# Moving the rounding of one weight quarter into the next item, and one GpSimd subtraction behind VectorE

**Profile.** How to read it: one execution, slowest core, us unless ns; L and a number is a source line. 1 busy time by engine, 2 the same in 40 slices (tenths; PEclk the granted TensorE clock), 3 DMA queues, 4 the chain that set the end, 5 groups by cost and what they waited for, 6 DMA issues and landing times.

```text
span 2018.5 us, 35965 instructions
## 1 busy us (share of the span) xinstructions
PE 1966.2 (97%) x12221; PEld 1669.4 (83%) x12221; DVE 1536.3 (76%) x3386; ACT 1317.0 (65%) x3796; POOL 940.4 (47%) x917
## 2 busy tenths in 40 slices
PE   7999999999999999999999999999999999999997
PEld 6777777888888888888888888888888888888774
DVE  6777765667666656688887887888878878888997
ACT  4676773545544545567777777777777777777785
POOL 3200014565665665644544544545445445454662
PEclk9999999999999999999999999999999999999999
DMA  7301102333433334412121121121211211212010
GB/s 263 100 28 48 54 1 82 118 100 95 140 96 97 123 102 77 129 42 82 32 64 53 33 84 32 32 84 32 64 53 33 84 32 32 84 33 84 29 31 37
DMA packets 91158, 142.21 MB, mean 70 GB/s; under 512 B 24914, under 2 KB 63058, under 8 KB 86498
## 3 DMA queue, kind: packets, MB, share of 16 engines
q1 hardware_dynamic: 69474, 89.55, 13.4%
q0 software_dynamic: 21504, 50.37, 8.7%
HBM read 119.93 MB, written 19.93 MB: 69 GB/s over the span
## 4 chain that ended last, share of the span: by engine, by line
PE 85%; DVE 7%; ACT 4%; DMA 2%; issue 2%; SPq 0%; POOL 0%; ACTq 0%; DVEq 0%
PE PS L1721 9%; PE PS L1733 9%; PE PS L1633 8%; PE PS L1499 8%; PE PS L1556 8%; PE PS L1706 6%; PE PS L1688 6%; PE PS L1647 4%; PE PS L1512 4%; PE PS L1691 3%; PE PS L345 3%; PE PS L1527 3%; PE PS L1542 2%; PE PS L501 1%; PE PS L1657 1%
## 5 line engine op out<-in xcount | busy, mean ns | idle before, releaser
L1304 POOL DMA_INDIRECT ffn_weights<-in_kcache,arena x256 | 259.8, 1015 | 78.0 <-issue 77.1
L2626 POOL DMA_INDIRECT vcache<-in_vcache,rows x256 | 249.9, 976 | 77.1 <-issue 55.6
L2475 ACT ACTIVATE pr<-pr,sm 128x640 f32<-128x640 f32 x256 | 209.4, 819 | 64.6 <-DVE sm L2085 64.4
L2101 DVE TENSOR_TENSOR prT_lo<-PS,prT_hi 128x512 fp32r<-128x512 f32 x320 | 208.8, 685 | 42.0 <-ACT prT_hi L2486 25.4
L2486 ACT ACTIVATE prT_hi<-PS 128x512 fp32r<-128x512 f32 x320 | 178.0, 597 | 67.9 <-PE PS L1706 67.8
L2085 DVE CUSTOM_DVE_ANT_0 pr<-PS,ffn_weights,sm 128x640 f32<-128x640 f32 x256 | 211.0, 878 | 0.5 <-PE PS L1691 0.5
L2632 POOL TENSOR_TENSOR vcached_lo<-vcache,vcached_hi 128x512 fp32r<-128x512 f32 x64 | 83.3, 1301 | 235.8 <-ACT vcached_hi L2457 235.8
L1706 PE MATMUL PS<-consts,pr 128*128 128x128 f32 x1280 | 172.1, 273 | 1.4 <-DVE prT_lo L2101 1.2
L1706 PEld LDWEIGHTS PS<-consts,pr 128*128 128x128 f32 x1280 | 149.6, 141 | 25.2 <-DVE prT_lo L2101 1.9
L1688 PE MATMUL PS<-kT_hi,qT_hi 128*128 128x320 f32 x512 | 155.2, 311 | 3.8 <-DVE sm L2085 2.4
L1688 PE MATMUL PS<-kT_lo,qT_hi 128*128 128x320 f32 x512 | 154.1, 309 | 0.0
(11 more groups left out here) (324 smaller groups left out, 6446.3 us busy)
## 6 DMA issues: line engine op xcount, KB each, us to landing
arena<-in_wqkv SPq DMA_DIRECT2D x16, 1536.0 KB
arena<-in_wo SPq DMA_DIRECT2D x16, 1024.0 KB
turned_keys<-ffn_weights POOLq DMA_DIRECT2D x64, 256.0 KB
kcache<-turned_keys SPq DMA_DIRECT2D x256, 64.0 KB
arena<-in_wcT SPq DMA_DIRECT2D x8, 1024.0 KB, 6.4
ffn_weights<-in_kcache,arena POOLq DMA_INDIRECT x256
vcache<-in_vcache,rows POOLq DMA_INDIRECT x256
arena<-in_xT SPq DMA_DIRECT2D x8, 256.0 KB, 7.8
```

The lines of the kernel that those rows point to most:

```text
L1304: pool.indirect_dma_start(out=key_pages[:, n % 2, c, :], out_offset=None, in_=T["kcache"], in_offset=bass.IndirectOffsetOnAxis(ap=key_rows ...
L2101: dve.tensor_tensor(prT2[1][:, n % 3, :, :].rearrange("p h n -> p (h n)"), bank(4 + n % 2), prT2[0][:, n % 3, :, :].rearrange("p h n -> p ...
L2475: act.activation(pr2[:, h, :], pr2[:, h, :], ACT.Exp, bias=nm2[:, h:h + 1], scale=-1.0, accum_out=rs2[:, h:h + 1]).then_inc(a2_ex, 1)
L2626: pool.indirect_dma_start(out=vcache[:, c, :], out_offset=None, in_=T["vcache"], in_offset=bass.IndirectOffsetOnAxis(ap=rows[:, g, b, c:c ...
```

**Timings so far.**

| what | before |
|---|---|
| time, median of 3 (us) | 2028.7 (2025.08 to 2028.84) |
| profiled execution: its time, its span (us) | 2021.16, 2018.5 |
| granted TensorE clock, mean | 0.998 |
| TensorE busy | 1966.2 us, 97% |
| VectorE busy | 1536.3 us, 76% |
| ScalarE busy | 1317.0 us, 65% |
| GpSimd busy | 940.4 us, 47% |
| chain that ended last | TensorE 85%, VectorE 7%, ScalarE 4%, DMA 2% |

**Reference program.**

```python
def _L1_cond2_ref(x, Wq, Wk, Wv, Wo, ..., k_cache, v_cache, block_table, cache_seqlens):
    B, S, HID = x.shape              # called with x of 8 x 128 x 512
    D, HQ, HK = (128, 32, 8)
    q = jnp.einsum('bsd,ed->bse', x, Wq).reshape(B, S, HQ, D)
    k = jnp.einsum('bsd,ed->bse', x, Wk).reshape(B, S, HK, D)
    v = jnp.einsum('bsd,ed->bse', x, Wv).reshape(B, S, HK, D)
    q = _rope(_rmsnorm(q, q_norm_w), pos)
    k = _rope(_rmsnorm(k, k_norm_w), pos)
    kc = k_cache[block_table].reshape(B, 512, HK, D)
    vc = v_cache[block_table].reshape(B, 512, HK, D)
    k_all = jnp.repeat(jnp.concatenate([kc, k], axis=1), 4, axis=2)
    v_all = jnp.repeat(jnp.concatenate([vc, v], axis=1), 4, axis=2)
    scores = jnp.einsum('bqhd,bkhd->bhqk', q, k_all) / jnp.sqrt(D)
    probs = softmax(where(valid, scores, -1e30))
    o = jnp.einsum('bhqk,bkhd->bqhd', probs, v_all).reshape(B, S, HQ * D)
    return jnp.einsum('bse,de->bsd', o, Wo)
```

**Patch.** ScalarE rounds quarter 2 of the next group's query weights in item `b = 6`, behind the cached values' high part and ahead of the exponentials, instead of at the end of item 5. GpSimd makes that quarter's low part in item 6 as well, behind the cached values' low part. In the same item GpSimd waits until VectorE has made the low part of quarter 3 before it makes that of the next item's cached keys. There are seven such items.

```diff
@@ ScalarE, step(i)
                 hi_of_cached_v(i)
+                if new_weights:
+                    hi_of_weights(g + 1, 2)
                 q = i - LAST
...
                 if b == B - 3 and g < G - 1:
-                    for part in range(3):
+                    for part in range(2):
                         hi_of_weights(g + 1, part)
@@ GpSimd, pool_paged
             for i in range(ITEMS):
+                g, b = group_of(i)
+                new_weights = b == B - 2 and g < G - 1
                 lo_of_cached_v(i)
+                if new_weights:
+                    lo_of_weights(g + 1, 2)
                 if i + 1 < ITEMS:
                     load_values(i + 1, (0, 1))
                     factors(i + 1)
                     load_values(i + 1, (2, 3))
+                    if new_weights:
+                        pool.wait_ge(a2_wl, QPARTS * (g + 1) + KT)
                     lo_of_cached_k(i + 1)
-                if i % B == B - 3 and i // B < G - 1:
-                    lo_of_weights(i // B + 1, 2)
```

**Estimate beforehand.** The prediction took TensorE, fed in a fixed order, as the bound where the change acts. 0.56 + 0.31 = 0.87 us per switch, times seven, is 6.1 us: 2028.7 - 6.1 = 2022.6 us, range 2018.5 to 2027.5.

**Outcome.** New time over old: 0.997, so close to no change.

The kernel after takes 2020.58 us (median of 15, 2016.86 to 2025.7), the kernel before 2027.61 us in the same runs (median of 15, 2023.29 to 2031.03); the ratio is 0.997, with an interval of 0.9959 to 0.9981. By the ratio it is faster by 0.3%, some 6 us; the medians are 7.0 us apart.

A forecast was written before the change was run, and what follows sets the result against it.

The forecast's parts named there:

- ScalarE's late quarter: End of item 5: moving one of ScalarE's three weight quarters ahead of item 6's exponentials takes 0.56 us off the path.
- VectorE's quarter 3: Weight switch: GpSimd's cached-keys subtraction put behind VectorE's fourth quarter gives VectorE back 0.6 us, the path at most 0.31.
- The way to the other side: GpSimd's later cached keys and value gathers hold up TensorE 1.5 us per switch: 2033 us; slower by over 0.2%: 0.06.
- the first step: ScalarE's quarter moved from the end of item 5 into idle time before item 6's exponentials: 0.56 us off the path.

**Why the prediction was right in its sum and off in its two terms.**

**The main cause.** In the item that switches weights, TensorE lost 0.90 us (17.62 us in place of 16.72), seven times, at two places. ScalarE rounded the third weight quarter (quarter 2) ahead of the finished output and so made VectorE's maxima late, for which TensorE's scores of the fourth head wait: 0.44 us, of which 0.42 stayed. GpSimd's subtraction of the cached keys held up VectorE's low part of the fourth quarter (quarter 3), for which the query projection waits: 0.47 us. The change takes both away: 6.2 us between the first and the last item's scores in the traces, 7.0 us between the medians (2027.61 to 2020.58), a ratio of 0.997 (0.9959 to 0.9981). The forecast was 2022.6 us, faster by 6.1 us, with a range of 2018.5 to 2027.5; time, direction and size came out.

**ScalarE's late quarter: the mechanism was right, its size was not.** The step said that the third quarter's 0.56 us comes off the path. ScalarE's chain did move by nearly that: the rounding of the output begins 0.25 us into the item in place of 0.78, and VectorE's first maximum 1.50 us in place of 2.03, both 0.53 us earlier. But TensorE meets that chain at the fourth head's scores, which begin only 0.34 us earlier (2.63 us into the item in place of 2.97); the rest became slack. Moving quarter 2 and leaving out GpSimd's wait gave 0.51 us an item (17.11 us), 3.89 us over all items. That it was ScalarE's queue and not GpSimd's subtraction of that quarter that stood in the way is shown by moving GpSimd's subtraction alone, with ScalarE's order as before: the item stayed at 17.62 us.

**VectorE's quarter 3: the mechanism was right, the bound was wrong.** The step said that the path sees at most 0.31 us of the 0.6 us that VectorE gets back. It had lost 0.47 us there, and GpSimd's wait by itself gave 0.49 us an item (17.13 us), 3.36 us over all items, with the quarter at 0.68 us in place of 1.26.

**Where the two sizes went wrong: the marker.** The prediction read the loss of each item from the spacing of GpSimd's subtraction of the cached keys, 17.31 and 17.04 us, and took this for two slow items, 0.58 and 0.31 us over. By TensorE's own first score matmul there is one slow item, 17.61 us, with two waits in it. The subtraction comes 12.84 us into that item, behind the first wait and ahead of the second (14.75 us). By then TensorE was 0.42 us late; the marker's 0.58 us is the slide of ScalarE's queue, which GpSimd follows. In the kernel before, the norm factors that GpSimd makes ahead of the subtraction begin 0.48 us behind ScalarE's squares of the keys (L2448) that they wait for, in the undisturbed item and in the slow one:

```profile
1389.58 0.26 ACT L2448 ACTIVATE square<-PS 128x128 bf16<-128x128 f32 x1
...
1406.89 0.25 ACT L2448 ACTIVATE square<-PS 128x128 bf16<-128x128 f32 x1
```

```profile
1390.06 0.59 POOL L2639 TENSOR_TENSOR norm_sums<-sm,pool_constants 128x5 f32<-128x5 f32 x1 [2.69 <-issue]
...
1407.37 0.59 POOL L2639 TENSOR_TENSOR norm_sums<-sm,pool_constants 128x5 f32<-128x5 f32 x1 [2.71 <-issue]
```

The items begin at 1382.17 and 1398.89 us, so both come 0.59 us later in the slow one. That 0.58 agrees with the quarter's 0.56 therefore doesn't show what TensorE lost, and the 0.31 is no more than the rest of the whole, 0.89 us. The sum survived because the two spacings together hold all of the excess; the split did not.

**The parts together.** Each part alone gives about half (3.89 and 3.36 us), and their sum, 7.25 us, is more than the 6.21 us of both. Of the surplus of 1.04 us, 0.72 us lie in the seven slow items, mostly because the wait at quarter 3 shrank from 0.47 to 0.36 us when quarter 2 alone was moved. 0.22 us lie in the items behind them, which with quarter 2 alone moved took 16.66 us each time, as in three of the seven switches before, in place of 16.72; why is open. The rest, 0.11 us, lies in item 1, where nothing was changed. So the worth of a part depends on what is already there: moving quarter 2 first gives 0.56 us per switch over all items and the wait on top of it 0.33 us, close to the prediction's 0.56 and 0.31; the wait first gives 0.48 and the quarter on top 0.41 us. That the first order comes near the predicted split is luck: its 0.56 us are made up of 0.42 us of the first loss, 0.09 of the second and some 0.05 from other items. With both parts every such item takes the 16.72 us of the undisturbed ones.

**The way to the other side did not come.** The prediction feared 10.5 us of loss from GpSimd's later work. The first gather of the next values moved from 3.54 to 4.18 us into the item, 0.64 us and not 1.3, since the cached values' low part came earlier too. The norm factors began 7.95 us into the item, not later than the 8.48 of before, with 1.40 us of idle time left ahead of them. The cached keys' low part was to start up to 0.7 us later, behind 1412.3 + 0.65 us, which by its old start of 1411.73 us is 1.2, and 0.7 only if the 0.56 us of the first step are taken off; it started 0.93 us later, 13.77 us into the item in place of 12.84. It ended at 1418.01 us, 1.67 us before the next item's scores need it (1419.68).

**What to carry to other kernels.**

Measure the length of a repeated item at the engine that bounds it, and at the first instruction of the item: a marker on another engine shifts loss between neighbouring items, and moves when the change moves it. The profile lets a matmul count as busy up to a modelled end, and that can hide a wait, so compare the distances between starts with those of an undisturbed item, not the printed idle time. Where a subtraction of GpSimd and one of VectorE with both inputs in SBUF run beside each other and the bounding engine waits for VectorE's, put GpSimd's behind VectorE's if GpSimd's result is needed later.

**What the runs showed of the hardware.**

VectorE's subtraction with both inputs in SBUF was held until GpSimd's subtraction had ended. Beside GpSimd it ended 0.56 us after GpSimd: at 1413.58 against 1413.02 us before, at 1417.47 against 1416.91 us with quarter 2 moved and no wait, at 1421.67 against 1421.11 us with GpSimd's quarter moved alone; alone it takes 0.68 us from its start. So it was in all seven switches of these three kernels, though VectorE began between 0.60 and 0.75 us ahead of GpSimd's end. An operation that only ran slower beside GpSimd would have got further in the longer stretches and ended sooner behind it. So the 1.15 to 1.31 us that the profile shows there are not slower work but mostly waiting, and depend on when GpSimd began. GpSimd's subtraction took 1.28 to 1.31 us in all of these cases and also alone. VectorE's subtraction with one input in PSUM was not held: in the kernel before, the probabilities' low part took its usual 0.69 us while GpSimd's subtraction ran from 1394.42 to 1395.72 us:

```profile
1394.58 0.69 DVE L2101 TENSOR_TENSOR prT_lo<-PS,prT_hi 128x512 fp32r<-128x512 f32 x1 [0.34 <-issue]
```

The Trainium skill's page "SBUF — State Buffer", in the section "SBUF: two separate sides", has the pair of ports that VectorE and GpSimd share as "an **exclusive lock**, not a bandwidth split", which whoever starts first holds for its whole instruction, and counts a VectorE operation with two SBUF inputs among those that need it, against a GpSimd operation that reads SBUF. By that rule, VectorE should end a fixed time after GpSimd, wherever it began; the traces agree, with 0.56 us in all 21 cases, while VectorE's own duration varied between 1.15 and 1.31 us.
